# First expert layer of a routed feed-forward: eleven slots of 256 tokens become eight of 256 and three of 128, with the weights copied to a fixed place by VectorE

## The edit

Eight slots hold 256 tokens and three hold 128, 2432 columns per row instead of 2816. The tables that assign blocks of 128 tokens to slots become longer. The weights of a row come in two loads of 512 KB, one for each half of the contraction; three buffers `wq` hold them. From the second row on, VectorE copies each slot's 128x512 weights of a half row from `wq` to the slot's fixed place in `wc`, picking the expert by a register, as soon as TensorE has read that slot's weights of the half row before; TensorE's matmuls then have fixed addresses. The partial sums of all eleven slots stay in PSUM between the two halves, two slots to a bank. Only the first row is done slot by slot with the gathers. The bias additions are spread, one per row, between the copies. The second layer takes the same matmuls in sixteen loads instead of eight.

```diff
-            for w in range(NWIN):
-                if w + 1 < NWIN:
-                    pe_win_transpose(t, w + 1)
-                for m in range(2):
-                    pe_expert(t, m, w, ereg)
-            for m in range(2, 32):
-                for w in range(NWIN):
-                    if 3 <= m < 11 and w % 6 == 0:
-                        pe_order(t, 2 * (m - 3) + w // 6)
-                    pe_expert(t, m, w, ereg)
+            for s in range(NWIN):
+                if s + 1 < NWIN:
+                    pe_win_transpose(t, s + 1)
+                pe_first_row(t, s, ereg)
+            for g in range(2, 64):
+                if g >= 6 and g % 2 == 0 and g // 2 - 3 < NT:
+                    pe_order(t, g // 2 - 3)
+                for s in range(NWIN):
+                    pe_expert(t, g, s)
...
-        def pe_expert(t, m, w, ereg):
-            n = unit(m, w)
-            if m >= 2 and w == 0 or m < 2 and w == 0:
-                t.wait_ge(WFS[m % 3], 32 * (m // 3 + 1))
-            if m == 0:
-                t.wait_ge(S["xt_ve"], 2 * w + 2)
-            if n >= 6:
-                t.wait_ge(S["g_act"], n - 5)
-            v = t.snap(ereg[w], min_val=0, max_val=3072)
-            for k in range(8):
-                ins = t.matmul(PS[n % 6][:, 0:WIN], wf[m % 3][:, bass.ds(v + 128 * k, 128)], xsT[:, w, k, :],
-                               start=(k == 0), stop=(k == 7))
-            ins.then_inc(S["f1_pe"], 1)
+        def pe_expert(t, g, s):
+
+            m, kh = divmod(g, 2)
+            t.wait_ge(S["wc_ve"], wc_at(g, s))
+            if kh == 0 and s < 6:
+                t.wait_ge(S["g_act"], NWIN * (m - 1) + min(s + 6, 10) + 1)
+            if kh == 1 and s >= 6:
+                t.wait_ge(S["g_act"], NWIN * m + s - 5)
+            for k in range(4):
+                ins = t.matmul(ps_slot(s), wc[:, 512 * s + 128 * k:512 * s + 128 * (k + 1)],
+                               xs_slot(s)[:, 4 * kh + k, :], start=(kh == 0 and k == 0 and s < 6),
+                               stop=(kh == 1 and k == 3), skip_group_check=True)
+            ins.then_inc(S["f1_pe"], 1)
...
+        def dve_weights(v, g, s, ereg):
+
+            if s == 0:
+                v.wait_ge(WQ[g % 3], 16 * (g // 3 + 1))
+            if g >= 3:
+                v.wait_ge(S["f1_pe"], f1_at(g - 1, s))
+            r = v.snap(ereg[s], min_val=0, max_val=1536)
+            v.tensor_copy(wc[:, 512 * s:512 * (s + 1)], wq[g % 3][:, bass.ds(r, 512)]).then_inc(S["wc_ve"], 1)
...
+            for g in range(3, 64):
+                for s in range(NWIN):
+                    dve_weights(v, g, s, ereg)
+                if g % 2 == 0 and g // 2 - 2 < NT:
+                    dve_order(v, g // 2 - 2)
...
-            for w in range(NWIN):
-                if w >= 4:
-                    g.wait_ge(S["xt_pe"], w - 3)
-                for hf in range(2):
-                    c = 2 * w + hf
...
+            for c in range(NCH):
+                if c >= 8:
+                    g.wait_ge(S["xt_pe"], c - 7)
...
-            for m in range(3, 32):
-                g.wait_ge(S["f1_pe"], rows_done(m - 3))
-                load_w1(g, m)
+            for n in range(3, 64):
+                if n < 5:
+                    g.wait_ge(S["f1_pe"], f1_at(1, 10))
+                else:
+                    g.wait_ge(S["wc_ve"], wc_at(n - 3, 10))
+                load_w1(g, n)
...
-            for w in range(NWIN):
-                for m in range(2):
-                    act_gelu(s, m, w, creg)
-            for m in range(2, 32):
+            for m in range(32):
...
-            n = unit(m, w)
-            s.wait_ge(S["f1_pe"], n + 1)
-            if n >= 2:
-                s.wait_ge(S["g_act"], n - 1 if m < 2 else n)
+            n = NWIN * m + w
+            s.wait_ge(S["f1_pe"], f1_at(2 * m + 1, w))
+            if n >= 1:
+                s.wait_ge(S["g_act"], n)
             v = s.snap(creg[w], min_val=0, max_val=TOK)
-            s.activation(h[:, bass.ds(v + hrow(m), WIN)], PS[n % 6][:, 0:WIN], AF.Gelu,
+            s.activation(h[:, bass.ds(v + hrow(m), width(w))], ps_slot(w), AF.Gelu,
                          bias=T["b1w"][:, 32 * w + m:32 * w + m + 1]).then_inc(S["g_act"], 1)
```

More of the change, by code:

```diff
@@ L23 @@
 WIN = 256
+NCH = 19
 EPS_LN = 1e-5
@@ L28 @@
 BATCH = {19: 0, 22: 1, 24: 2, 27: 3, 29: 4}
-K_W256, K_TIE, K_TID, K_MOD, K_WGT = 0, 11, 15, 31, 33
-K_COLS = 34
+K_TIE, K_TID, K_MOD, K_WGT, K_REG, K_E16, K_E512, K_JP, K_JX, K_J2, K_Q0, K_ISS = (
+    0, 4, 20, 22, 23, 27, 31, 35, 46, 57, 68, 79)
+K_COLS = 90
 def pack_weights(inp):
@@ L55, in pack_weights @@
     p = np.arange(128)[:, None]
-    k[:, K_W256:K_W256 + NWIN] = WIN * np.arange(NWIN)
+    e = np.arange(4)
+    k[:, K_REG:K_REG + 4] = TOK * e
+    k[:, K_E16:K_E16 + 4] = 16 * e
+    k[:, K_E512:K_E512 + 4] = 512 * e
+    k[:, K_JP:K_JP + 11] = [0, 1, 2, 3, 4, 5, 6, 7, 8, 8, 99]
+    k[:, K_JX:K_JX + 11] = [0, 1, 2, 3, 4, 5, 6, 7, 99, 99, 99]
+    k[:, K_J2:K_J2 + 11] = [0, 2, 4, 6, 8, 10, 12, 14, 16, 17, 0]
+    k[:, K_Q0:K_Q0 + 11] = [-1] * 8 + [0, 1, 2]
+    k[:, K_ISS:K_ISS + 11] = [0] * 8 + [1, 1, 1]
     k[:, K_TIE:K_TIE + 4] = [4, 3, 2, 1]
@@ L162, in build @@
         sb(f"sz{i}", [128, 1024], BF16, R1 + 20480 + 2048 * i)
-    for i in range(3):
-        sb(f"wf{i}", [128, 4096], BF16, R1 + 8192 * i)
+    for i in range(6):
+        sb(f"wq{i}", [128, 2048], BF16, R1 + 4096 * i)
+    sb("wc", [128, NWIN * 512], BF16, R1 + 12288)
     for i in range(5):
@@ L204, in build @@
     win = [T[f"win{i}"] for i in range(6)]
-    wf = [T["wf0"], T["wf1"], T["wf2"]]
+    wq = [T[f"wq{i}"] for i in range(6)]
     xs = [T["xs0"], T["xs1"]]
@@ L228, in win_read, with width, chunk0, xs_slot @@
         return use(gs, 3 if kind else 1) + 1
-    def unit(m, w):
-        return 2 * w + m if m < 2 else NWIN * m + w
+    def width(s):
+        return WIN if s < 8 else 128
+    def chunk0(s):
+        return 2 * s if s < 8 else 8 + s
+    def xs_slot(s):
+        c = 1024 * chunk0(s)
+        return T["xsT"][:, c:c + 8 * width(s)].rearrange("p (k j) -> p k j", j=width(s))
+    def ps_slot(s):
+        c = 256 * (s // 6)
+        return PS[s % 6][:, c:c + width(s)]
+    def f1_at(g, s):
+        return NWIN * (g - 1) + s + 1
+    def wc_at(g, s):
+        return NWIN * (g - 2) + s + 1
     def dt_buf(u):
         return PS[6 + u % 2 if u < 24 else 4 + u % 2], ab[u % 4] if u < 20 else av[u % 4]
-    def rows_done(m):
-        return 2 * NWIN if m < 2 else NWIN * (m + 1)
+    def wq_of(c):
+        i = (1, 2, 0, 3, 4, 5)[c % 6]
+        return i, 16 * ((22, 21, 21, 0, 0, 0)[i] + c // 6 + 1)
     with contextlib.ExitStack() as es:
@@ L247, in build @@
         WINS = [S[f"win{i}"] for i in range(6)]
-        WFS = [S[f"wf{i}"] for i in range(3)]
+        WQ = [S[f"wq{i}"] for i in range(6)]
         SL = [S[f"sl{i}"] for i in range(3)]
         SX = [S[f"sx{i}"] for i in range(5)]
-        GX = [S[f"gx{i}"] for i in range(4)]
+        GX = [S[f"gx{i}"] for i in range(8)]
         YI = [S[f"yi{i}"] for i in range(8)]
@@ L259, in wo_read @@
         def wo_read(c):
-            half, q = divmod(c, 4)
-            return (S["fa_pe"], 8 * half + 8) if q == 3 else (S["wo_pe"], 3 * half + q + 1)
+            half, q = divmod(c, 8)
+            return (S["fa_pe"], 8 * half + 8) if q == 7 else (S["wo_pe"], 7 * half + q + 1)
         def sp(s):
@@ L371, in pool @@
             g.wait_ge(S["xc_act"], 32)
-            for m in range(3):
-                load_w1(g, m)
+            for n in range(3):
+                load_w1(g, n)
             for it in range(NT + 1):
@@ L389, in pool @@
             g.wait_ge(S["op_pe"], NT)
-            for w in range(NWIN):
-                if w >= 4:
-                    g.wait_ge(S["xt_pe"], w - 3)
-                for hf in range(2):
-                    c = 2 * w + hf
-                    g.indirect_dma_start(out=T[f"xg{c % 8}"][:], out_offset=None, in_=ln2_tok,
-                                         in_offset=bass.IndirectOffsetOnAxis(ap=T["idxw"][:, c:c + 1], axis=0)
-                                         ).then_inc(GX[w % 4], 16)
-            for m in range(3, 32):
-                g.wait_ge(S["f1_pe"], rows_done(m - 3))
-                load_w1(g, m)
+            for c in range(NCH):
+                if c >= 8:
+                    g.wait_ge(S["xt_pe"], c - 7)
+                g.indirect_dma_start(out=T[f"xg{c % 8}"][:], out_offset=None, in_=ln2_tok,
+                                     in_offset=bass.IndirectOffsetOnAxis(ap=T["idxw"][:, c:c + 1], axis=0)
+                                     ).then_inc(GX[c % 8], 16)
+            for n in range(3, 64):
[3 more added lines that the diff above has]
+                    g.wait_ge(S["wc_ve"], wc_at(n - 3, 10))
+                load_w1(g, n)
+            for c in range(3):
+                g.wait_ge(S["wc_ve"], wc_at(61 + c, 10))
+                load_wo(g, c)
+            g.wait_ge(S["f1_pe"], f1_at(63, 10))
+            for c in range(3, 6):
```

(227 more changed lines are left out.)

67 lines of the change are left out of this document (13 added, 54 removed), and 3 rows, old and new, of the table SEMS.

## The computation

```python
def layernorm(x): return (x - mean(x)) / sqrt(var(x) + 1e-5)

x = x + layernorm(attn_block(layernorm(x)))        # untouched by the change
t = layernorm(x).reshape(-1, 1024)                 # 2048 tokens per core
logits = t @ W_router                              # [2048, 4]
expert_idx = argmax(logits, axis=-1)               # one of 4 experts per token
h = gelu(einsum('th,ehi->tei', t, W1) + b1)        # W1 [4, 1024, 4096]; only the chosen expert is kept
intermediate = einsum('te,tei->ti', onehot(expert_idx), h)
y = layernorm(intermediate @ Wo + bo + t)          # Wo [4096, 1024], shared
x = x + y
```

## The kernel as it stood

| what | before |
|---|---|
| time, median of 3 runs | 1135.22 us (1134.14 to 1136.03) |
| profiled execution: its own time / span of the slowest core | 1130.18 us / 1128.4 us |
| spans of the eight cores | 1117.1 to 1128.4 us |
| PE busy | 1022.1 us (91%) |
| VectorE busy | 510.1 us (45%) |
| ScalarE busy | 492.1 us (44%) |
| mean granted TensorE clock, slowest core | 0.960 |
| share of the chain that ended last: first layer's matmuls (L729) | 29% |
| DMA moved | 147.52 MB, mean 131 GB/s |

### Its profile

How to read it: one execution, slowest core, us unless ns; L and a number is a source line. 1 busy time by engine, 2 the same in 40 slices (tenths; PEclk the granted TensorE clock), 3 DMA queues, 4 the chain that set the end, 5 groups by cost and what they waited for, 6 DMA issues and landing times.

```text
span 1128.4 us, 19467 instructions; the slowest of 8 cores (1117.1 to 1128.4 us)
## 1 busy us (share of the span) xinstructions
PE 1022.1 (91%) x6394; PEld 572.7 (51%) x6394; DVE 510.1 (45%) x1050; ACT 492.1 (44%) x899; POOL 297.5 (26%) x418
## 2 busy tenths in 40 slices
PE   3799998999999997289999999999999999999950
PEld 2344443333344454276777777777776444444420
DVE  4687766767658878432232000000000010593996
ACT  4465443787778853224444444444443000040322
POOL 4232211111144455341100101001012211236672
PEclk9899998999999999599999999999999999999985
DMA  9665555565274443467999454545546957986542
GB/s 230 153 133 111 74 91 88 83 104 93 34 173 141 141 140 125 108 152 158 232 215 219 86 104 76 104 86 89 100 76 114 235 78 116 151 186 207 168 166 93
DMA packets 56784, 147.52 MB, mean 131 GB/s; under 512 B 6483, under 2 KB 14931, under 8 KB 56694
## 3 DMA queue, kind: packets, MB, share of 16 engines
q0 software_dynamic: 41712, 102.62, 48.8%
q1 hardware_dynamic: 14982, 43.67, 11.8%
HBM read 188.58 MB, written 29.36 MB: 193 GB/s over the span
## 4 chain that ended last, share of the span: by engine, by line
PE 73%; DVE 11%; DMA 7%; issue 3%; POOL 3%; ACT 1%; SPq 0%; POOLq 0%; DVEq 0%; ACTq 0%
PE ps L729 29%; PE ps L594 20%; PE ps L549 10%; PE ps L656 9%; DMA lbi<-ln_tok 3%; DMA x2g<-x_tok,idxc 2%; DVE Y L884 2%; DVE Y L890 1%; PE ps L647 1%; PE ps L633 1%; DVE fst L864 1%; DVE fst L865 1%; DVE acc L916 1%; PE ps L715 1%; DMA x<-x_loc 1%
## 5 line engine op out<-in xcount | busy, mean ns | idle before, releaser
L729 PE MATMUL ps<-xsT,wf 128*128 128x256 bf16 x2816 | 374.6, 282 | 2.6 <-DMA wf<-w_t 2.0
L729 PEld LDWEIGHTS ps<-xsT,wf 128*128 x2816 | 270.4, 96 | 104.2 <-issue 13.0
L1190 ACT ACTIVATE h<-ps,b1w 128x256 f32 x352 | 167.2, 475 | 228.0 <-PE ps L729 226.8
L594 PE MATMUL ps<-lnT,win 128*128 128x512 bf16 (+1 forms) x1152 | 236.4, 361 | 5.4 <-issue 3.7
L1011 DVE TENSOR_TENSOR Y<-ps,Y 128x512 f32<-128x512 f32 x32 | 21.6, 689 | 368.0 <-PE ps L549 350.8
L594 PEld LDWEIGHTS ps<-lnT,win 128*128 128x128 bf16 x1152 | 101.7, 99 | 137.3 <-issue 26.8
L916 DVE SCALAR_TENSOR_TENSOR acc<-xs,conv_w,acc 128x512 f32<-128x512 bf16 x192 | 129.8, 743 | 0.0
L454 POOL DMA_DIRECT2D wf<-w_t x64 | 33.9, 537 | 329.7 <-PE ps L729 299.8
L656 PE MATMUL ps<-wout,y 128*128 128x512 bf16 x512 | 115.9, 379 | 0.0
L549 PE MATMUL ps<-wf,h 128*128 128x512 bf16 x512 | 110.7, 379 | 0.0
L1136 ACT ACTIVATE fsc<-fsc,eps 128x1 f32<-128x1 f32 x32 | 9.3, 290 | 207.2 <-DVE fsc L866 137.9
(11 more groups left out here) (146 smaller groups left out, 988.6 us busy)
## 6 DMA issues: line engine op xcount, KB each, us to landing
wf<-w_t POOLq DMA_DIRECT2D x64, 512.0 KB, 8.2
x<-x_loc SPq DMA_DIRECT2D x32, 512.0 KB, 5.1
win<-w_in_t POOLq DMA_DIRECT2D x64, 256.0 KB, 4.5
x_tok<-x SPq DMA_DIRECT2D x16, 512.0 KB, 4.7
lb_tok<-lbo SPq DMA_DIRECT2D x16, 512.0 KB, 9.5
wf<-wo_t POOLq DMA_DIRECT2D x16, 512.0 KB, 8.2
h<-wo_t POOLq DMA_DIRECT2D x7, 1024.0 KB, 14.9
wout<-w_out_t POOLq DMA_DIRECT2D x8, 512.0 KB, 7.5
```

The costliest lines, as they stand in the source:

```text
L594: ins = t.matmul(PS[q % 4][:, 0:n], win[slot][:, 128 * k:128 * (k + 1)], lnT[:, k, c0:c0 + n], start=(k == 0), stop=(k == 7))
L729: ins = t.matmul(PS[n % 6][:, 0:WIN], wf[m % 3][:, bass.ds(v + 128 * k, 128)], xsT[:, w, k, :], start=(k == 0), stop=(k == 7))
L1190: s.activation(h[:, bass.ds(v + hrow(m), WIN)], PS[n % 6][:, 0:WIN], AF.Gelu, bias=T["b1w"][:, 32 * w + m:32 * w + m + 1]).then_inc(S["g_a ...
```

## Forecast, written ahead of the run

TensorE was taken to bound the first layer, slowed by register addresses: 30 rows of 11.81 us become 31 of 9.2, saving 69 us. With some 12 us from the start stage, 1135 minus 81 gives 1054 us, range 1034 to 1084.

## Timing with the edit

New time over old: 0.9517, so faster.

| what | before | after |
|---|---|---|
| time, median of 4 runs | 1135.46 us (1134.14 to 1136.03) | 1078.63 us (1078.35 to 1083.81) |
| ratio, after to before | | 0.9517, interval 0.9491 to 0.9544 |
| profiled execution: its own time / span of the slowest core | 1130.18 / 1128.4 us | 1083.81 / 1082.0 us |
| PE busy | 1022.1 us (91%) | 943.6 us (87%) |
| VectorE busy | 510.1 us | 694.2 us |

The account below looks back on a forecast made before the run.

Parts of the forecast that it names:

- the address costs this much: First layer's matmuls: register work for the weights' address makes 134 ns of about 107 ns each, only in a long run.
- 384 fewer of 2816 columns in a row: First-layer row: these columns go from TensorE's path, leaving 64 matmuls of 256 columns and 24 of 128.
- the forecast of 8.3 us: TensorE's time per first-layer row at fixed addresses: 6.85 us for 256-column matmuls plus 1.5 us for 128-column ones.
- about 0.9 us a row: First layer: TensorE's loss per row waiting for eleven chained gelus, 6.8 us from the half's start against 5.9.
- the forecast's 0.575: Each chained gelu on ScalarE in the first layer: 475 ns plus an estimated 0.1 us between two.
- not 9.2: First-layer row after the change: 9.2 us, including the loss to the gelus, against 11.81 us before.
- Forecast at 0.28 us apiece: VectorE's eleven weight copies per half row: estimated 0.28 us each, below 399 ns, hidden.
- forecast 12 us saved: Start stage: one row per slot instead of two and 19 gathers for 22 save some 12 us after longer tables.
- 81 us of gain: Whole kernel: 69 us from the first layer's rows and some 12 us from the start stage, off 1135 us.
- slow copies on VectorE: First layer: if copies cost 0.4 us with their register work, VectorE binds and the kernel takes about 1080 us.

## Afterwards

### Why the prediction was right, and which of its terms were off

**The main cause.** Before the change TensorE was held at 133 ns per matmul by taking the weights' address from a register, and copied weights at fixed addresses took that hold away. With the new slots and tables, but with the copies left out and the address from a register again, a row of the first layer cost 11.73 us against 11.70 in the same stretch of the kernel before, and the kernel took 1130.9 us against 1134.6, although its end was 6.8 us shorter for another reason, told below. With the copies a row costs 10.05 us and the kernel 1078.63 us. The clock was not the reason: it was granted at 1.00 from 690 to 760 us in all these kernels, and at 1.00 in the early burst of sixteen matmuls that ran at 109 ns from start to start. The forecast said that the address costs this much, and only in a long run of matmuls: right. What part of the address work takes the time is not shown; the register operations that the profile lists beside these matmuls last 46 ns each.

**What narrower slots bring.** The forecast counted 384 fewer of 2816 columns in a row as part of the gain. By themselves they brought nothing: 88 matmuls at register addresses still took 11.73 us, as the cost came per matmul and not per column. Only beside the copies do the columns count; then a row needs 8.35 us of TensorE (739 matmuls in 70.11 us, in the kernel whose gelus do not wait for each other), and the forecast of 8.3 us was right.

**The gelu chain: mechanism right, size short.** It was forecast that TensorE would lose about 0.9 us a row to eleven gelus that each wait for the one before, with an estimated 0.1 us between two. The gap is 0.19 us. Eight times 0.66 and three times 0.56 us are 7.0 us, where eleven times the forecast's 0.575 are 6.3; and TensorE starts another 0.14 us after the end of the gelu it waits for. It loses 1.7 us a row, and the row came out at 10.05 us, not 9.2. Over 31 rows that is 26 us of the forecast gain that did not come. That the chain is the cause is shown by the kernel in which no gelu waits for its predecessor and each writes to columns of its own: 1035.1 us, 43.5 us less, with TensorE without a pause in the later rows. The Trainium skill, page "ScalarE: Activation LUTs", section "What ACT_TABLE_LOAD costs", has an ACTIVATE with a pointer bias at 280 ns plus 0.833 ns per element, and back-to-back ones overlapping by about 93 ns. By that eleven unchained gelus are 8 times 400 and 3 times 294 ns, an estimate of 4.1 us. The trace agrees as far as it goes: single ones last 0.47 and 0.37 us where the Trainium skill would have 0.49 and 0.39, and eleven unchained ones ran in 4.31 us, less than the 4.9 us of their lengths, so they do overlap; TensorE's half row of about 4.3 us set that pace, so by how much they could is not shown.

**VectorE's copies.** Forecast at 0.28 us apiece, below the 0.4 us of a two-input operation, and hidden behind TensorE: right. One lasts 0.296 us, and eleven with nothing to wait for run in 2.31 us, 0.21 us apart, so 22 of them are 4.6 us of a row of 10.05. With the gelus unchained the same copies let TensorE run rows of 8.35 us without a pause. The Trainium skill, page "VectorE: DVE Perf Modes", section "The perf-mode tier table (the rule you actually need)", puts copies of bf16 in SBUF in the fastest mode and two-input operations one tier below. The order agrees: 0.296 against 0.399 us for the same 512 elements.

**The start stage: forecast 12 us saved, got about 3.** The forecast took the second row's matmuls and three of 22 gathers out of this stage. The first matmul of the rows that run row by row, the second row now and the third before, came at 503.6 us, 7.4 us earlier than before (511.0; medians of the cores). Most of the rest of the 12 us went to the gathers' pace: the last one was issued at 496.5 us before and at 495.4 us after, though it is the 19th and not the 22nd, because the first could start only 3.6 us later. The longer tables are 2.7 us of that (6.7 us from the first table operation to the gathers' indices, 4.0 before). Then 4.8 of the 7.4 us were lost again: the loads of the fourth and fifth half rows may start only at the end of the first row, and TensorE idles 4.4 us behind them on the slowest core. With these two loads issued earlier, to buffers of their own, the layer took 4.8 us less from the first copied weights on.

**A gain that the prediction did not see.** The end of the kernel became some 7 us shorter. The output weights are now read in pieces of half the size, so their successors' loads start earlier, and two 1 MB loads instead of three start just before the gathers of the residual: the first gather's wait fell from 22.77 to 17.57 us. With that one gate put back the wait was 22.63 us and the kernel took 1086.10 us.

**The sum.** 81 us of gain were predicted. Less 26 for the longer rows and 9 for the start, plus 7 at the end, 53 us are left. The profiled executions have 49.5: the second layer starts 42.5 us earlier (820.9 against 863.4, medians of the cores), and what follows is 7.0 us shorter. The medians of the time differ by 56.8 us; the terms do not account for the last few us of that, and their source is open; executions of the kernel after alone differ by 5.5 us (1078.35 to 1083.81). So the time fell within the range partly by luck: two misses that cost time, 35 us together, were covered by a part of the range, up to 1084 us, that had been laid out for slow copies on VectorE. For copies of 0.4 us with VectorE as the bound the forecast named about 1080 us, and that the kernel took 1078.6 bears this case out in no way: the copies last 0.296 us, and the gelu chain bound the rows.

### What to carry to other kernels

Count what one matmul costs besides its columns: where a long run is slower per matmul than a short burst of the same shape, and the granted clock is the same in both, the address arithmetic may be the bound, and then fewer columns bring nothing until the addresses are fixed. A chain of operations that wait for each other costs the sum of durations and gaps even on an engine that is 45% busy; when the engine ahead becomes faster, look at which half of a period its inputs arrive in and add the gap from a measured chain. And a buffer that is released in smaller pieces moves every transfer behind it, which can pay in a stage far away.

### What the runs showed of the hardware that was not expected

- A ScalarE operation that waits for its predecessor starts 0.19 us after that one's end as the profile gives it (0.47 us long, 0.66 us apart); eleven that do not wait ran in 4.31 us at TensorE's pace, 0.39 us apart on average, so they overlap.
- Matmuls with a weights address from a register take 133 ns apiece in a long run, whether they have 256 or a mix of 256 and 128 columns: inside a slot they start some 124 ns apart at either width, and the rest falls mostly at the borders of the slots. A burst of sixteen with 256 columns, after a wait, took 1.91 us and started them 109 ns apart. At fixed addresses they start 109 ns apart with 256 columns and 56 ns with 128.
- With the gelus unchained the rows between 540 and 620 us were held up by transfers: the DMA engines showed a share of 1.02 at 196 GB/s, and VectorE waited 46.1 us for weights over the kernel. At 10.05 us a row this limit had hardly shown: 8.4 us of such waits from 500 to 720 us, in two waits at the start.
- In the start stage both kernels have idle stretches, up to 6.6 us long on VectorE, that the profile puts down to something it calls remote. What it is was not tried.
